# Graph attention on eight cores: a second tile in f16 halves, a fifth row-sum addition on GpSimd, and another order

### What is the reference?

```python
Wh = jnp.einsum('bnf,of->bno', h, W)
ei = Wh @ a1
ej = Wh @ a2
att = ei[:, :, None] + ej[:, None, :]
att = _bn(att, g1, b1)
att = jnp.where(att >= 0, att, ALPHA * att)
att = _bn(att, g2, b2)
att = jax.nn.softmax(att, axis=2)
att = att * adj
h_prime = jnp.einsum('bij,bjo->bio', att, Wh)
h_prime = _bn(h_prime, g3, b3)
return jax.nn.elu(h_prime)
```

### Which lines change?

Tile 5 joins tile 1 in SPLIT. In the attention stage it is copied to its f16 high half by ScalarE and has its low half taken by VectorE, as tile 1 is, and its products are twelve in f16. In the first stage the split holds for Wh too: tiles g and g + 4 go in pairs, so the pair of tiles 1 and 5 is now written as a whole in halves, where it was half in f32 and half in f16. The addition of tile 3 to the row sums goes from VectorE to GpSimd, which then has tiles 1, 2, 3, 4 and 6; VectorE keeps 5 and 7. The order of the calls is new on TensorE, ScalarE, VectorE and GpSimd.

```diff
-SPLIT = (1,)
+SPLIT = (1, 5)
...
             for i in range(B + LAG):
+                add(i - 2, 2)
+                add(i - 2, 3)
+                add(i - 2, 4)
+                add(i - 2, 6)
                 add(i - 1, 1)
-                add(i - 1, 2)
-                add(i - 1, 4)
-                add(i - 1, 6)
...
             for i in range(B + LAG):
+                products(i - 1, 1)
+                products(i - 1, 2)
+                products(i - 1, 3)
+                products(i - 1, 4)
+                products(i - 1, 5)
+                products(i - 1, 6)
                 products(i - 1, 7)
+                sums(i - 1)
+                turn_inverse(i - 1)
                 products(i, 0)
-                products(i, 1)
-                products(i, 2)
-                products(i, 3)
-                products(i, 4)
-                sums(i)
-                products(i, 5)
-                turn_inverse(i)
-                products(i, 6)
...
             for i in range(B + LAG):
-                exp(i - 2, 3)
-                take(i - 3, 0)
-                high(i - 2, 1)
-                take(i - 3, 1)
-                squares(i - 4, 0)
-                exp(i - 2, 4)
-                relu(i - 2, 6)
-                relu(i - 2, 7)
-                exp(i - 2, 5)
-                exp(i - 2, 6)
-                place_e(i - 1)
-                relu(i - 1, 0)
-                relu(i - 1, 1)
-                exp(i - 2, 7)
-                exp(i - 1, 0)
-                relu(i - 1, 2)
                 relu(i - 1, 3)
-                exp(i - 1, 1)
                 relu(i - 1, 4)
-                squares(i - 4, 1)
                 exp(i - 1, 2)
+                take(i - 2, 0)
+                take(i - 2, 1)
                 relu(i - 1, 5)
+                high(i - 1, 1)
+                exp(i - 1, 3)
+                exp(i - 1, 4)
+                relu(i - 1, 6)
+                exp(i - 1, 5)
+                relu(i - 1, 7)
+                exp(i - 1, 6)
+                squares(i - 3, 1)
+                high(i - 1, 5)
+                exp(i - 1, 7)
+                place_e(i)
+                relu(i, 0)
+                relu(i, 1)
+                relu(i, 2)
+                squares(i - 2, 0)
+                exp(i, 0)
+                exp(i, 1)
...
             for i in range(B + LAG):
-                add(i - 1, 3)
+                inverse_rows(i - 2)
+                mask(i - 1, 2)
+                low(i - 1, 1)
                 logits(i - 1, 5)
+                mask(i - 1, 3)
                 logits(i - 1, 6)
                 logits(i - 1, 7)
                 mask(i - 1, 4)
                 mask(i - 1, 5)
+                mask(i - 1, 6)
+                low(i - 1, 5)
+                mask(i - 1, 7)
                 add(i - 1, 5)
+                norm(i - 2, 0)
                 logits(i, 0)
                 logits(i, 1)
-                norm(i - 2, 0)
-                add(i - 1, 7)
-                mask(i - 1, 6)
-                mask(i - 1, 7)
-                invert(i - 1)
-                mask(i, 0)
-                logits(i, 2)
-                inverse_rows(i - 1)
                 norm(i - 2, 1)
                 if i == 2:
                     first_centre()
+                add(i - 1, 7)
+                mask(i, 0)
+                logits(i, 2)
                 logits(i, 3)
+                mask(i, 1)
                 logits(i, 4)
-                mask(i, 1)
-                mask(i, 2)
-                mask(i, 3)
-                low(i, 1)
+                invert(i - 1)
```

### Where does the old version spend its time?

The page is one execution under the profiler, slowest core; times in us unless marked ns, Lnnn a source line. Parts: engine busy times, 40 slices in busy tenths (PEclk is TensorE's granted clock), DMA queues, the critical chain, the costliest instruction groups (busy, mean ns, idle before and its releaser), DMA issues. The chain is left out here.

```text
span 996.6 us, 15145 instructions; the slowest of 8 cores (987.9 to 996.6 us)
## 1 busy us (share of the span) xinstructions
PE 885.3 (89%) x5779; PEld 548.2 (55%) x5779; DVE 811.1 (81%) x1232; ACT 678.4 (68%) x807; POOL 255.1 (26%) x135
## 2 busy tenths in 40 slices
PE   2899994584499999999999999999949999999987
PEld 2799993463144444444444444444525656767876
DVE  4777755798879999999999999999768855869742
ACT  3899991693876888888889888888454252544530
POOL 1111110000324334243433333334211022414220
PEclk9999997555699999999999999999969999999989
DMA  8488833745266766787877777866230001212001
GB/s 225 138 255 260 286 128 105 220 167 153 85 185 207 213 225 212 246 282 221 268 257 234 240 240 232 262 207 220 82 107 11 22 1 64 85 38 90 2 22 65
DMA packets 59354, 163.48 MB, mean 164 GB/s; under 512 B 5272, under 2 KB 28432, under 8 KB 55184
## 3 DMA queue, kind: packets, MB, share of 16 engines
q1 hardware_dynamic: 56688, 158.31, 48.8%
q0 software_dynamic: 2592, 4.20, 2.6%
HBM read 147.61 MB, written 19.07 MB: 167 GB/s over the span
## 5 line engine op out<-in xcount | busy, mean ns | idle before, releaser
L893 PE MATMUL c_p_u<-c_masked,wh 128*128 128x512 f32 x896 | 395.9, 596 | 10.7 <-DVE c_masked L1045 10.5
L893 PEld LDWEIGHTS c_p_u<-c_masked,wh 128*128 128x128 f32 x896 | 168.2, 191 | 211.7 <-issue 197.0
L961 ACT ACTIVATE c_prob<-c_y,exp_bias,bend_sign 128x1024 f32<-128x1024 f32 x128 | 155.6, 1236 | 60.5 <-DVE c_y L1032 45.8
L1045 DVE TENSOR_TENSOR c_masked<-c_prob,adjr 128x1024 f32<-128x1024 f32 x128 | 177.5, 1418 | 4.1 <-PE c_p_u L893 2.9
L850 POOL TENSOR_TENSOR c_acc<-c_acc,c_prob 128x1024 f32<-128x1024 f32 x48 | 116.7, 2432 | 226.2 <-DVE c_acc L850 177.3
L1032 DVE SCALAR_TENSOR_TENSOR c_y<-c_p_e,line_scale,c_y 128x1024 f32<-128x1024 f32 x128 | 157.8, 1273 | 3.6 <-ACT c_y L943 3.6
L943 ACT ACTIVATE c_y<-eb,relu_bias,relu_scale 128x1024 f32<-128x1024 f32 x128 | 153.1, 1233 | 1.1
L282 PE MATMUL a_pw<-a_wt_hi,a_hth 128*128 128x256 f16 x256 | 70.9, 277 | 4.7 <-DVE a_htl L185 2.5
L229 ACT ACTIVATE a_h<-a_xin,a_shift,a_rstd 128x256 f32<-128x256 f32 x128 | 66.1, 600 | 12.9 <-DVE a_shift L179 12.9
L282 PE MATMUL a_pw<-a_wt_hi,a_htl 128*128 128x256 f16 x256 | 71.0, 277 | 0.0
L282 PE MATMUL a_pw<-a_wt_lo,a_hth 128*128 128x256 f16 x256 | 71.0, 277 | 0.0
(11 more groups left out here) (387 smaller groups left out, 1617.2 us busy)
## 6 DMA issues: line engine op xcount, KB each, us to landing
adjr<-in_adj_t SPq DMA_DIRECT2D x128, 512.0 KB, 5.8
a_xin<-in_x SPq DMA_DIRECT2D x16, 1024.0 KB, 8.9
wh_dram<-a_wh SPq DMA_DIRECT2D x16, 1024.0 KB, 10.6
wh<-wh_dram SPq DMA_DIRECT2D x16, 1024.0 KB, 7.1
b_tb<-tau_dram SPq DMA_DIRECT2D x16, 512.0 KB, 5.1
eb<-e_dram SPq DMA_DIRECT2D x16, 512.0 KB, 7.1
adjr<-in_adj SPq DMA_DIRECT2D x16, 512.0 KB, 3.9
c_rinv_all<-z_dram SPq DMA_DIRECT2D x15, 512.0 KB, 4.9
```

Source lines behind the costliest of these rows:

```text
L893: mm = e.matmul(p_u[:, o, half(h)], w, p, start=(t == 0 and n < 2), stop=(t == T - 1 and n >= len(terms) - 2), skip_group_check=True)
L961: e.activation(prob[:, g % PR, :], y[:, g % YR, :], ACT.Exp, bias=shift[:, t, b:b + 1], scale=sg[:, t:t + 1]).then_inc(exp_done, 1)
L1045: e.tensor_tensor(masked[:, g % MR, :], prob[:, g % PR, :], adjr[:, g % ADJ, :], ALU.mult).then_inc(mask_done, 1)
```

### What were the times without the change?

| what | value |
|---|---|
| time, median of 3 runs | 997.68 us (996.77 to 1003.62) |
| profiled execution, its time | 998.35 us |
| profiled execution, span of the slowest core | 996.6 us |
| TensorE busy in the span | 885.3 us (89%) |
| VectorE busy | 811.1 us (81%) |
| ScalarE busy | 678.4 us (68%) |
| GpSimd busy | 255.1 us (26%) |
| granted clock in 530 to 560 us | 1.00 |

### What was expected?

TensorE bounds the kernel before; after, VectorE's 26.5 us plus 1.8 us of stalls beside GpSimd make a 28.3 us period against 28.52. Gaining 0.2 us a graph, 3 us, plus a little from the stage before, gives 994 us, range 985 to 1009.

### Faster or slower?

Run time went up by 0.57%.

| | before | after |
|---|---|---|
| time, median (7 runs each) | 999.73 us | 1005.08 us |
| ratio to before, 95% interval | | 1.0057 (1.0037 to 1.0077) |
| profiled execution, slowest core | 996.6 us | 1003.8 us |
| median core of each die | 991.1 and 992.0 us | 999.9 and 999.3 us |
| first to last `logits` of the slowest core | 252.9 to 704.7 us | 251.2 to 712.0 us |

The account below looks back on a forecast made before the run.

Parts of the forecast that it names:

- TensorE bounds the kernel, and the f16 tile saves it 0.85 us a graph: Attention stage: TensorE is busy throughout; a second split tile saves 13.6 us in sixteen graphs if nothing else binds.
- The rest of the sum: Attention stage: VectorE's own work stays, 26.5 us without stalls; stalls of 1.8 us; ScalarE gets one more copy.
- VectorE and GpSimd exclude each other on operations that read only SBUF: Attention stage: fourteen VectorE operations, 16.1 us, and five GpSimd additions, 11.8 us, take at least 27.9 us a graph together.
- A little from the stage before: Stage before attention: two copies of a tile pair become one, a little gain beyond the 3 us.
- ScalarE would be near 27.3 us: Attention stage: with one more copy, ScalarE's work comes near 27.3 us a graph.
- The other side: Attention stage: single logits half cover GpSimd additions, nearly full ScalarE passes on the wait; 1010 us; slower by over 1%: 0.20.

### Why was the prediction wrong?

The forecast was 994 us, a small gain; the kernel became slower, by 5.7 us. Its 1005.08 us lie inside the stated range of 985 to 1009 us, but not for the reasons given there.

**The main cause** is one call in TensorE's new list: the turn of the inverse stands directly behind the row sums it depends on. TensorE waits at least 0.30 us there in each graph, and in 9 of 15 graphs of the slowest core the granted clock falls from 1.00 to 0.50 behind the gap, so that eight matmuls take 5.36 instead of 3.66 us. That is 8.8 us of waits and 14.8 us of slow clock against 12.8 us won by the second f16 tile. Moved to that place alone in the kernel before, the call cost 22.7 us (1021.36 against 998.67 us), with the same 0.30 and 1.70 us. With half a tile of work put between the sums and the turn in the changed kernel, the gap was gone, the clock was 0.98 to 1.00 between 300 and 680 us, the period became 27.69 us, and the median cores gained 13 to 15 us. The kernel took 997.55 us, 0.9992 of the kernel before: the loss was gone, and most of the gain stayed hidden behind the slowest core, where masks waited 9.8 us for adjacency tiles.

Step by step:

- *TensorE bounds the kernel, and the f16 tile saves it 0.85 us a graph.* Right. With the gap filled, the period was 27.69 us against 28.52 us, 0.83 us less. Without the second f16 tile the slowest core of the changed kernel took 1024.1 instead of 1003.8 us, 13.6 us for the tile in sixteen graphs and 6.8 us for four more falls of the clock.
- *The rest of the sum lists what each engine has to do, and nothing for what TensorE would wait for.* This is the step that failed. The forecast read the diff of TensorE's list as an order without a price. Before, a whole tile of products stood between the sums and the turn and hid VectorE's reciprocal; the diff shows that it is gone. The trace before has most of the price: the sums ended at 517.15 us and the reciprocal at 517.40, 0.25 us later, while TensorE worked on; in the changed kernel TensorE stood still for 0.30 us. What such a gap does to the clock in the middle of the stage the trace before could not show, and it was the larger part, 14.8 of 23.6 us. The forecast had no term for the clock, though it was at 1.00 from 300 to 680 us and so had only one way to go.
- *VectorE and GpSimd exclude each other on operations that read only SBUF, so the period can't be under 27.9 us and will be 28.3.* The exclusion is real, and it goes both ways: in the changed kernel a mask took 2.19 us beside GpSimd, and GpSimd's additions rose from 2.37 to 3.01 us in the middle of the stage, while most masks kept their 1.2 us. The Trainium skill says in "SBUF — State Buffer" (Who interferes with whom) that the ports which VectorE and GpSimd share are an exclusive lock, and that a VectorE instruction with two inputs in SBUF contends with a GpSimd instruction that reads SBUF; the 2.19 and 3.01 us agree with that. But the floor was put too high: with all five additions on GpSimd and the gap filled the period was 27.69 us. And it didn't bind in the changed kernel, where VectorE's busy time was 27.11 to 28.45 us in three stretches of 30 us, against 29.49 before. It is near, though: at the period of 27.69 us VectorE was busy for 29.96 of 30 us. Taking GpSimd's fifth addition away made the changed kernel slower, 1022.16 us, since VectorE then came later to the reciprocal.
- *A little from the stage before.* Right: the first `logits` of the slowest core came at 251.2 instead of 252.9 us, 1.7 us sooner.
- *ScalarE would be near 27.3 us.* It was busy for 25.9 to 27.4 us in 30, and wasn't what TensorE waited for.
- *The other side, 1010 us by a period of 29.3.* The mean period was 29.47 us from the first turn to the last (292.16 to 704.70 us over 14), but through TensorE's wait and clock, not through VectorE and ScalarE. That this rival's period came out is luck.

### What carries over to other kernels?

On an engine that is full, a call that depends on another engine's answer to the call just ahead costs the round trip in every round, however small both calls are. Put independent work between the two, and look for such pairs first when an order is changed.

Price an idle gap of TensorE by what its clock does behind it, too. Here 0.30 us of waiting brought 1.70 us of slower matmuls, nearly six times as much, and over 15 graphs the two came to 23.6 us, more than the 12.8 us that the change saved.

When such a call is moved, follow what it releases: moving this one by a whole tile shifted a transfer in a queue that the adjacency tiles share, masks on the slowest core then waited 22.2 us for those tiles, and the kernel took 1009.50 us.

### What did the runs show of the hardware?

- A gap of 0.30 us behind 1.84 us of one-column matmuls, with the turn of 0.27 us after it, was enough for the granted clock to fall to 0.50. Without the gap, the same sixteen matmuls in every graph left it at 1.00 throughout 300 to 680 us on all cores of the kernel before.
- The fall doesn't come every time: in 9 of 15 graphs, nearly in turns, in the changed kernel, and in 13 of 15 in that kernel with one f16 tile, behind the same gap of 0.30 us. A fall costs the same 1.70 us in most of them. With the turn moved away, idle gaps of 0.85 us and more behind the sums brought falls too, in four of six graphs of the slowest core.
- The eight cores run the same program on the same amount of data, and with the gap filled they ended between 978.7 and 995.8 us. The adjacency tiles behind the transfer of the inverse took 7.3 to 7.8 us to land in six graphs of the slowest of them, and at most 6.7 us on the fastest. A gain that seven cores have doesn't show in the time of the slowest.
